# Issuing the output stores of a norms stage from ScalarE instead of SyncE

**Profile.** One profiled execution on the slowest core, in us unless ns is written; L12 is line 12 of the kernel. 1 busy time (PEld: TensorE's weight loads), 2 busy tenths in 40 slices (PEclk: granted clock), 3 DMA queues, 4 the chain that ended last, 5 costly groups with the idle time before them and its releaser, 6 DMA issues. The chain is left out here.

```text
span 4685.7 us, 85700 instructions
## 1 busy us (share of the span) xinstructions
PE 4495.1 (96%) x26648; PEld 3334.5 (71%) x26648; DVE 3403.4 (73%) x5152; ACT 3024.3 (65%) x5235; POOL 1224.9 (26%) x1475
## 2 busy tenths in 40 slices
PE   7999997899999999999999999999999999999798
PEld 6787876677777777777777777777777777777576
DVE  2202012888888888888888888888888888889454
ACT  2101011777777777777777777777777777777597
POOL 5444542111111111222221111111111112221474
PEclk9999998999999999999999999999999999999887
DMA  4222222323322223223322232223322322332697
GB/s 139 78 74 76 74 78 90 100 88 95 103 97 90 92 94 101 92 92 99 101 92 92 92 103 91 91 94 100 99 92 94 100 95 91 95 105 77 219 393 262
DMA packets 278098, 507.63 MB, mean 108 GB/s; under 512 B 43408, under 2 KB 92560, under 8 KB 277904
## 3 DMA queue, kind: packets, MB, share of 16 engines
q1 hardware_dynamic: 225616, 480.62, 31.1%
q10 hardware_dynamic: 52288, 25.18, 2.2%
HBM read 346.30 MB, written 92.28 MB: 94 GB/s over the span
## 5 line engine op out<-in xcount | busy, mean ns | idle before, releaser
L686 ACT ACTIVATE pt_hi<-t_ps 128x512 f16<-128x512 f32 x2048 | 1112.2, 594 | 728.2 <-PE t_ps L594 639.6
L781 DVE TENSOR_REDUCE neg_max<-s_ps 128x1 f32<-128x1024 f32 x1024 | 1252.2, 1223 | 351.9 <-PE s_ps L582 329.4
L766 DVE SCALAR_TENSOR_TENSOR pt_lo<-t_ps,pt_hi 128x512 f16<-128x512 f32 x2048 | 1305.5, 679 | 39.7 <-ACT pt_hi L686 35.5
L698 ACT ACTIVATE probs<-s_ps,shift 128x1024 f32<-128x1024 f32 x1024 | 1143.6, 1117 | 126.8 <-DVE shift L785 57.1
L594 PE MATMUL t_ps<-ident,probs 128*128 128x128 f32 x8192 | 1082.7, 275 | 68.7 <-ACT probs L698 65.6
L594 PEld LDWEIGHTS t_ps<-ident,probs 128*128 128x128 f32 x8192 | 929.8, 141 | 279.9 <-DVE pt_lo L766 125.1
L855 POOL TENSOR_TENSOR inv_wide<-inv,ones 128x128 f32<-128x128 f32 x512 | 194.7, 402 | 2289.5 <-DVE inv L803 1241.3
L582 PE MATMUL s_ps<-k_sb,q_x 128*128 128x512 f32 x2048 | 695.1, 420 | 4.5 <-DMA q_y<-q_x 4.5
L582 PE MATMUL s_ps<-k_sb,q_y 128*128 128x512 f32 x2048 | 646.6, 397 | 0.0
L610 PE MATMUL pv_ps<-pt_hi,v_sb 128*64 128x512 f16 x4096 | 624.8, 385 | 0.0
L582 PEld LDWEIGHTS s_ps<-k_sb,q_x 128*128 128x128 f32 x2048 | 344.8, 189 | 205.6 <-issue 161.5
(11 more groups left out here) (98 smaller groups left out, 6099.6 us busy)
## 6 DMA issues: line engine op xcount, KB each, us to landing
k_sb<-k_scr SPq DMA_DIRECT2D x256, 512.0 KB, 3.9
v_sb<-v_scr SPq DMA_DIRECT2D x128, 512.0 KB, 3.4
x_in<-x SPq DMA_DIRECT2D x63, 1024.0 KB, 7.8
x_in<-x SPq DMA_DIRECT2D x128, 256.0 KB, 3.3
q_x<-q_y SPq DMA_DIRECT2D x256, 128.0 KB, 2.2
q_y<-q_x SPq DMA_DIRECT2D x256, 128.0 KB, 2.3
p_scr<-proj SPq DMA_DIRECT2D x128, 256.0 KB, 2.0
p_in<-p_scr SPq DMA_DIRECT2D x32, 1024.0 KB, 9.0
```

Source lines behind the costliest of these rows:

```text
L686: nc.scalar.mul(pt_hi[:, p % 2, k // NT, half * (MT // 2):(half + 1) * (MT // 2), (k % NT) * P:(k % NT + 1) * P], t_ps[half].rearrange("p ...
L698: nc.scalar.activation(probs[:, k % 2, :], s_ps[k % 2][:, :], ACT.Exp, bias=shift[:, k % 2:k % 2 + 1], accum_out=sums[:, p % 2, k % NT, k ...
L766: nc.vector.scalar_tensor_tensor(out=pt_lo[at], in0=t_ps[half].rearrange("p (t n) -> p t n", n=P), scalar=P_SCALE, in1=pt_hi[at], op0=ALU. ...
L781: nc.vector.tensor_reduce(neg_max[:, b], s_ps[k % 2][:, :], AX.X, ALU.max, negate=True).then_inc(max_done, 1)
```

**Timings so far.**

| | before |
|---|---|
| median time | 4681.97 us |
| profiled execution, its own time | 4687.46 us |
| its span in the profile | 4685.7 us |
| busy over the span: TensorE, VectorE, ScalarE, GpSimd | 96%, 73%, 65%, 26% |
| 4500 to 4550 us (norms): TensorE, ScalarE busy | 50.00 us, 48.02 us |
| 4500 to 4550 us: granted TensorE clock, moved by DMA | 0.93, 396 GB/s |
| 4600 to 4650 us (norms): TensorE, ScalarE busy | 50.00 us, 42.98 us |
| 4600 to 4650 us: granted TensorE clock, moved by DMA | 0.80, 273 GB/s |

**Reference program.**

```python
Q = _conv(x, Wq, 1)                       # 1x1
K = _conv(x, Wk, r)                       # 2x2, stride 2
V = _conv(x, Wv, r)
attn = softmax(einsum('bhnd,bhmd->bhnm', Qh, Kh) * scale + bias)
out = einsum('bhnm,bhmd->bhnd', attn, Vh)
p = _conv(out, Wproj, 1)
mu = p.mean(axis=(0, 2, 3)); var = p.var(axis=(0, 2, 3))
p = (p - mu) * rsqrt(var + EPS) * bn_gamma + bn_beta
y = x + p
yt = y.transpose(0, 2, 3, 1)              # layer norm over the 512 channels
yt = (yt - mu2) * rsqrt(var2 + EPS) * ln_gamma + ln_beta
return yt.transpose(0, 3, 1, 2)
```

**Patch.** The store of a chunk is issued by ScalarE, behind the `o` that it stores and a wait for that `o` to be finished; SyncE issues loads only. The wait for the last stores at the end moves to ScalarE too.

```diff
                     if there(s + 2, CHUNKS):
                         load(s + 2, (j + 2) % 4)
-                    if there(s - 5, CHUNKS):
-                        sp.wait_ge(o_done, s - 4)
-                        sp.dma_start(out_chunks[(s - 5) // NCH, (s - 5) % NCH], o[:, (j + 1) % 2]
-                                     ).then_inc(stored[(j + 1) % 2], 16)
                 load(0, 0)
                 load(1, 1)
-                run(sp, step, 5)
-                for j in range(2):
-                    sp.wait_ge(stored[j], 16 * CHUNKS // 2)
+                run(sp, step, 0)
...
                         last.then_inc(o_done, 1)
+                        act.wait_ge(o_done, s - 4)
+                        act.dma_start(out_chunks[(s - 5) // NCH, (s - 5) % NCH], o[:, i]).then_inc(stored[i], 16)
                 run(act, step, 5)
+                for j in range(2):
+                    act.wait_ge(stored[j], 16 * CHUNKS // 2)
```

**Predicted.** In the norms ScalarE and TensorE were taken to set the pace, not transfers. Fourteen steps without slack at 0.84 us, 11.8 us, less what waits return, gave about 8 us: 4690 us, range 4679 to 4704 us.

**Outcome.** The kernel needs nearly the same time, 0.37% more.

The kernel with the stores on ScalarE takes 4701.83 us (median of 13 runs, 4693.43 to 4713.54) against 4683.12 us (13 runs) before: a ratio of 1.0037, with a 95% interval of 1.0025 to 1.005. It is slower: the medians are 18.7 us apart.

What follows compares the result with a forecast made beforehand.

Steps and rivals of the forecast that it cites:

- ScalarE and TensorE run neck and neck: Norms stage, 32 chunks: ScalarE waits 18 times for variance matmuls, 38.8 us; in the 14 or so other steps no slack.
- the load engine loses nothing that matters: SyncE without the store: `p_in` loads may go out a little earlier, but nothing in the steady part waits for them.
- The term for one chunk: On ScalarE, per store: 0.12 us overlap lost, at most 0.32 us to see the semaphore, 0.40 us issue; together 0.84 us.
- What TensorE's waits give back: Norms steps where ScalarE waits for TensorE: a wait of 1.06 us or more exceeds its own 0.84 us, returning some time.
- The sum for the stage: Norms: fourteen times 0.84 us is 11.8 us, less some returned in waiting steps: about 8 us, or 0.2%.
- the direction it leaned to: Whole kernel: no change beyond 0.3%, leaning slower; chance of slower 0.35, of faster 0.07.
- the 0.3% that was called likeliest: Whole kernel: time within 0.3% of the time before, chance 0.58.
- The strong case against: ScalarE's store issue takes 0.96 us, 1.40 us per chunk; 14 to 16 steps give about 4704 us; slower overall: chance 0.35.

**Why the prediction was right, and what it under-sized.**

**The main cause.** In the norms ScalarE's own work sets the step wherever TensorE's matmuls don't. Moving the store onto ScalarE puts the store's issue, and register work for its address, between `o`, ScalarE's last operation on one chunk, and `bn`, its first on another: in the loop `bn` begins 3.77 to 4.04 us after `o` instead of 2.82 us. The kernel went from 4683.12 to 4701.83 us (ratio 1.0037, 1.0025 to 1.005). That ScalarE's time is what costs was shown both ways. With the stores left on SyncE and a useless ScalarE operation that puts off `bn` by 0.78 us a chunk, the kernel took 4696.84 us (1.0024, 1.0013 to 1.0035). With the stores on ScalarE and `o` cut from four operations to one, which leaves out the gamma and beta of three of the four channel tiles, `bn` again began about 3.00 us after `o`, and the kernel took 4682.44 us (1.0000, 0.9987 to 1.0014).

The distance from `o` to `bn` and the time go together: the two short distances have the time of the kernel before, the three long ones are slower. The order among those three is within the spread of their runs. Where the store is issued in the loop, the four steps of one round of it are averaged (3.77, 3.77, 4.04 and 3.90 us for the changed kernel; 2.91, 3.22, 2.96 and 2.92 us with the short `o`).

| what ScalarE does behind `o` | `o` to `bn`, us | time, us | ratio to before |
|---|---|---|---|
| nothing (before) | 2.82 | 4683 to 4684 | 1 |
| store in the loop, but `o` 0.84 us shorter | 3.00 | 4682.44 | 1.0000 |
| store, written out without the loop | 3.44 | 4696.36 | 1.0021 |
| useless operation, store on SyncE | 3.60 | 4696.84 | 1.0024 |
| store, in the loop (the change) | 3.87 | 4701.83 | 1.0037 |

**Point by point.**

- That ScalarE and TensorE run neck and neck, and that ScalarE has no slack in the steps without a wait: right. Those steps went from 7.59 us to 8.54 us and more, and the added time passed through whole.
- That the load engine loses nothing that matters and that earlier loads gain nothing: right. `p_in`'s loads did go out sooner, `x_in`'s issue fell from 0.96 to 0.37 us, and `bn` waited for `p_in` three times, 7.4 us, where it had been 7.3 us. With the short `o` the DMA moved 397 GB/s with the stores on the second queue, against 396 GB/s before. The stores themselves land later in the changed kernel, 8.1 us after their issue instead of 5.9 us in the median, but `o` waited for one only once, for 0.8 us (1.1 us before).
- The term for one chunk, 0.84 us (0.12 us of overlap, 0.32 us to see the semaphore, 0.40 us of issue): near in size, with one part under a wrong name. The 0.32 us was read off SyncE, and SyncE's rows before show register work there, for the store's address, begun when `o` ended (4510.29 us). Outside the loop, where the address is a constant, SyncE's store followed the end of `o` after 0.02 us:

```profile
L980 SPq FUSED_REGOPS  x1: 205/205/205, 4510.3 to 4510.3; - x1
...
4427.91 2.92 ACT L1018 ACTIVATE o<-z,vecs 128x512 f32<-128x512 f32 x4
...
4430.85 0.38 SPq L980 DMA_DIRECT2D out<-o  x1
```

- On ScalarE it is the same: 0.33 us from `o` to the issue in the loop, 0.03 us outside it. What the sum did leave out are some 0.1 us from the issue to `bn`, and in two of the loop's four steps another 0.13 and 0.27 us. So a store costs 0.95, 0.95, 1.22 and 1.08 us in the four steps, 1.05 us in the mean, and 0.62 us outside the loop. With the loop written out ScalarE's idle time ahead of `bn` fell from 22.4 to 14.1 us in the stage.
- What TensorE's waits give back was sized on one step with 1.06 us of wait. It depends on the clock that TensorE is granted, which the forecast left out. Four stretches show it, each a whole number of steps: three steps of the kernel before, three later ones of it, four of the changed kernel, and three with the loop written out (us, busy us and instructions of TensorE, its weight load, VectorE, ScalarE and GpSimd; granted TensorE clock, DMA share, GB/s). The granted clock here is a mean: read microsecond by microsecond it is 1.00 (2.4 GHz) or 0.50 (1.2 GHz), but for those in which it changes.

```profile
4490.21:4514.17 23.96, 23.96 (x134) 17.12 (x133) 14.07 (x9) 22.90 (x30) 16.50 (x7) 0.93 1.05 395
4580.20:4607.41 27.21, 27.21 (x135) 19.25 (x134) 14.26 (x9) 23.00 (x32) 16.63 (x6) 0.81 0.98 346
4512.19:4546.78 34.59, 33.89 (x177) 23.17 (x176) 18.54 (x12) 30.80 (x41) 22.24 (x8) 0.90 1.01 363
4480.13:4507.35 27.22, 27.22 (x134) 19.19 (x133) 14.17 (x9) 23.33 (x31) 16.64 (x6) 0.81 1.01 349
```

- At 0.93 three steps before took 23.96 us, with TensorE never idle and 1.06 us of wait on ScalarE. In the changed kernel ScalarE sets every step, 34.59 us for four or 25.9 us for three: 2.0 us lost. The forecast's terms give 3 x 0.84 - 1.06 = 1.5 us for these, so the logic held there and the term for a chunk was short. At 0.81 three steps before took 27.21 us, with 4.2 us of wait; with the loop written out, a store of 0.62 us in each step, three took 27.22 us. There the store cost nothing.
- The sum for the stage, about 8 us (fourteen steps without slack at 0.84 us, less what the next waiting step absorbs): the profiled pair came near it, partly by luck. From the first `o` to the end the norms grew by 7.5 us at the same mean granted clock:

```profile
4427.91:4685.70 257.79, 243.25 (x1269) 174.96 (x1267) 137.64 (x88) 220.39 (x290) 150.02 (x57) 0.84 0.89 326
4427.18:4692.50 265.32, 248.20 (x1271) 175.32 (x1269) 136.98 (x88) 222.55 (x290) 149.29 (x57) 0.84 0.86 309
```

- Both terms of that sum are larger than forecast, though. All 26 steps with a store ahead of a `bn` paid, 22.4 us of idle time and about 26 times 0.11 us of lost overlap, 25.3 us; and the waits for the variance in this part fell by about 17 us, from 31.5 to 14.4 us. Over all runs the median grew by 18.7 us. So the direction it leaned to and the range of 4679 to 4704 us held, but 4690 us was short by 12 us, and the change fell just beyond the 0.3% that was called likeliest.
- The strong case against, an issue as slow as `x_in`'s 0.96 us because both queues are filled at once: it did not happen. The store and the `x_in` load are issued within 0.12 us of each other (4508.84 and 4508.72 us) and take 0.39 and 0.37 us. The forecast's upper bound of 4704 us was this rival's time. That the measured time fits under it is in part luck.

**Against two rules.** The Trainium skill, "Perfetto Trace Analysis", under DMA Optimizations, says that it may make sense to give inputs one issuing engine and outputs another, above all where there are loops or control flow. This case doesn't agree: it does just that and took 1.0037 of the time, because here the output engine had no slack. The Trainium skill, "DMA: Bandwidth & Descriptors", under "Issuing engines are not separate DMA queues", says that transfers begun by several engines interleave on the same DMA engines and that only the time to begin them is saved. The rate agrees, with 397 GB/s for two queues (with the short `o`) and 396 GB/s for one; the interleaving itself no run here shows.

**What isn't settled.** Why the medians lie 18.7 us apart and the profiled pair, behind the first store, only 7.5 us. The granted clock goes with the time: its mean over an execution was 0.978 to 0.983 in 29 runs before and 0.975 to 0.979 in 13 runs after, and 0.978 to 0.983 again with the short `o`. Where it was 0.979, the kernel before took 4688.97 to 4695.21 us (six runs) and the changed one 4693.43 to 4695.59 us (three runs). So a part of the loss, perhaps a large one, may come by way of a lower clock when ScalarE is slower; no run separates this from the longer steps themselves. Open too is why the step that closes a round of the loop costs 0.27 us more (4.04 instead of 3.77 us). There the time lies behind the issue, and it is gone when the loop is written out, but which instruction takes it was not isolated.

**What to carry to other kernels.**

The price of a transfer on a compute engine is not its issue alone: it is everything that the engine's queue does between the compute ahead of it and the compute behind it, address registers in a loop included. Before a store goes to the engine that makes its data, see whether that engine idles in the stage itself (48.02 of 50 us busy was the warning here, where the whole span said 65%) and whether any consumer waits for what the old issuer would do sooner. A wait that is to absorb an added cost has to be held against that cost step by step, and at the clock of that step: at a granted clock of 0.93 three steps held 1.06 us of wait against about 3.15 us of added work, at 0.81 they held 4.2 us. When a gap is to be named, look at which instructions the queue ran in it.

**What was not expected of the hardware.**

An engine that waits for its own operation and then issues a transfer loses little by the wait: 0.03 us passed from the end of `o` to the issue. The register work for a store's address in a loop, 0.24 us of records and 0.33 us of gap, cost nearly as much as the issue (0.39 us), on ScalarE as on SyncE. And the same SyncE issue of `x_in` took 0.96 us when it came directly behind two other issues and 0.37 us when it came alone.
